# A language-model tower on one core: the layer-norm normalisation moved from VectorE to ScalarE

**Trace summary.** One profiled execution on the slowest core, in us unless ns is written; L12 is line 12 of the kernel. 1 busy time (PEld: TensorE's weight loads), 2 busy tenths in 40 slices (PEclk: granted clock), 3 DMA queues, 4 the chain that ended last, 5 costly groups with the idle time before them and its releaser, 6 DMA issues.

```text
span 667.1 us, 10988 instructions
## 1 busy us (share of the span) xinstructions
PE 487.1 (73%) x3626; PEld 344.8 (52%) x3626; DVE 477.9 (72%) x868; ACT 324.2 (49%) x535; POOL 214.5 (32%) x270
## 2 busy tenths in 40 slices
PE   2489999999999999988599999996000000029997
PEld 2257777777777777778344444442000000018886
DVE  3585888878888888887735557666799989964442
ACT  0322444444444444432466653345999374238770
POOL 7135777777777777554100000000000000000000
PEclk9677999999999999995799999998555555559999
DMA  7000111111111111000000000000000000010444
GB/s 238 0 18 9 40 36 34 33 32 32 32 32 32 32 32 32 25 18 8 17 0 0 0 1 1 0 0 0 0 0 0 0 0 0 0 63 32 137 145 128
DMA packets 18954, 20.68 MB, mean 31 GB/s; under 512 B 2760, under 2 KB 17648, under 8 KB 18928
## 3 DMA queue, kind: packets, MB, share of 16 engines
q1 hardware_dynamic: 16368, 16.02, 7.4%
q0 software_dynamic: 2560, 4.33, 2.6%
HBM read 11.95 MB, written 8.39 MB: 30 GB/s over the span
## 4 chain that ended last, share of the span: by engine, by line
PE 62%; DVE 16%; issue 14%; ACT 3%; POOL 3%; DVEq 1%; ACTq 0%; POOLq 0%
PE lo_bank L1342 9%; PE scores_ps L1404 4%; PE scores_ps L1409 4%; PE scores_ps L1405 4%; DVE big L1108 4%; PE lo_bank L1327 3%; PE qws_bank L1384 3%; PE scores_ps L1254 2%; PE qws_bank L1335 2%; DVE absmax L1075 2%; PE lo_bank L1273 2%; DVE big L1095 2%; PE scores_ps L1456 2%; PE scores_ps L1457 2%; PE kv_bank L1216 2%
## 5 line engine op out<-in xcount | busy, mean ns | idle before, releaser
L1154 PE MATMUL turn_bank<-ident,maxima 128*1 128x128 f32 (+1 forms) x6 | 1.9, 322 | 132.4 <-DVE maxima L777 130.8
L1033 DVE TENSOR_REDUCE absmax<-big (+3 forms) x34 | 56.2, 1657 | 26.4 <-ACT big L565 26.2
L1154 PEld LDWEIGHTS turn_bank<-ident,maxima 128*1 128x1 f32 (+1 forms) x6 | 0.5, 80 | 133.7 <-DVE maxima L777 131.7
L1342 PEld LDWEIGHTS lo_bank<-big 128*128 128x128 f32 x512 | 64.8, 205 | 0.0
L1342 PE MATMUL lo_bank<-big 128*128 128x33 f32 x512 | 64.6, 283 | 0.0
L549 POOL TENSOR_TENSOR onorm<-meansq,minus_half 128x8 f32<-128x8 f32 x32 | 52.8, 1651 | 24.9 <-DVE meansq L993 24.9
L565 ACT ACTIVATE big<-scores_ps 128x512 f32 (+1 forms) x64 | 34.7, 597 | 47.2 <-DVE quant L1057 32.3
L1075 DVE TENSOR_REDUCE absmax<-big 128x1 f32<-128x1536 f32 (+1 forms) x32 | 55.8, 1747 | 1.2 <-DVE big L1095 0.8
L565 ACT ACTIVATE big<-kv_bank,scales 128x256 f32<-128x256 f32 x64 | 26.8, 470 | 46.9 <-PE kv_bank L1220 46.9
L901 DVE TENSOR_SCALAR big<-big,meanvar,rstd 128x256 f32 (+1 forms) x64 | 39.1, 610 | 14.2 <-POOL rstd L555 8.1
L565 ACT ACTIVATE big<-turn_bank 128x256 f16<-128x256 f32 (+1 forms) x96 | 29.8, 339 | 32.4 <-PE turn_bank L1303 15.6
(11 more groups left out here) (214 smaller groups left out, 1462.7 us busy)
## 6 DMA issues: line engine op xcount, KB each, us to landing
h_kept<-big SPq DMA_DIRECT2D x32, 128.0 KB
xregion<-h_kept SPq DMA_DIRECT2D x8, 512.0 KB, 4.0
out_h<-xregion SPq DMA_DIRECT2D x16, 256.0 KB, 2.3
xregion<-in_L_ffn_w_up SPq DMA_DIRECT2D x1, 768.0 KB, 5.6
xregion<-in_L_ffn_w_gate SPq DMA_DIRECT2D x1, 768.0 KB, 7.8
xregion<-in_L_ffn_w_down SPq DMA_DIRECT2D x1, 768.0 KB, 9.6
big<-in_L_tok_base_weight,idx_slot POOLq DMA_INDIRECT x32, 2.9
big<-in_L_tok_lora_A,idx_slot POOLq DMA_INDIRECT x32, 2.3
```

The lines of the kernel that those rows point to most:

```text
L1033: dve.tensor_reduce(absmax[:, at(n * MF + k, piece)], big[:, at(n * GF + k * GW, piece * GW)].rearrange("p (m n) -> p m n", m=piece), AX.X ...
L1342: last = pe.matmul(lo_bank[:, h * DV:(h + 1) * DV], probs[:, c % 2, h % HG, h // HG], v_ring[:, c % GT, h], start=False, stop=(h == H - 1) ...
```

**Old kernel.**

| quantity | before |
|---|---|
| median of 3 runs | 664.18 us (663.76 to 669.6) |
| span of the profiled execution | 667.1 us |
| busy over the span: PE / DVE / ACT / POOL | 73% / 72% / 49% / 32% |
| busy from 182.5 to 248 us (65.5 us, 8 tiles): PE / DVE / ACT / POOL | 63.62 / 52.93 / 27.73 / 50.87 us |
| granted TensorE clock in that stretch | 1.00 |

**Task.**

```python
def _layernorm(x, axis=-1, eps=1e-05):
    m = jnp.mean(x, axis=axis, keepdims=True)
    v = jnp.var(x, axis=axis, keepdims=True)
    return (x - m) / jnp.sqrt(v + eps)
...
    h = _L0_tok_ref(x, L0_tok_base_weight, L0_tok_lora_A, L0_tok_lora_B)   # gather + rank-8 LoRA term
    h = h + _L0_attn_ref(_layernorm(h, axis=-1), L0_attn_Wq, L0_attn_Wk, L0_attn_Wv, L0_attn_Wo, L0_attn_norm_w)
    h = h + _L0_ffn_ref(_layernorm(h, axis=-1), L0_ffn_w_gate, L0_ffn_w_up, L0_ffn_w_down)
```

**Modification.** ACT computes `h * rstd + shift` with its Identity function and one scale and one bias per row, where DVE computed `(h - mean) * rstd`. DVE computes `shift = -mean * rstd`, one element per row. Both layer norms change. In ACT's order of work the second norm stands before the copy of the turned k, the first norm after that copy and before the copy of the state product. TensorE and POOL are unchanged.

```diff
+        shift = sb("shift", [P, 2, 2])
...
+        shift_ready = sem("shift_ready")
+        shift2_ready = sem("shift2_ready")
...
+            def normed(g, c, which, dst, ready, done):
+
+                tile_wait(act, ready, g, c)
+                act.activation(dst[:, c % 2:c % 2 + 1], h_all[:, at(g * GT + c, 1), :], ACT.Identity,
+                               bias=shift[:, c % 2, which:which + 1], scale=rstd[:, c % 2, which:which + 1]
+                               ).then_inc(done, 1)
+
             def iteration(g, u):
...
                     copy(lora_t[0:R, c % 2], turn_bank[0:R, KD * P:KD * P + P]).then_inc(lora_t_ready, 1)
+                c = u - 4
+                if due(g, c):
+                    normed(g, c, 1, xn2, shift2_ready, xn2_ready)
                 c = u
                 if due(g, c):
 
                     tile_wait(act, k_turned, g, c)
                     copy(qkt_ring[:, c % GT, NG:2 * NG], two_blocks(kv_bank)).then_inc(k_t_ready, 1)
+                c = u + 1
+                if due(g, c):
+                    normed(g, c, 0, xn, shift_ready, xn_ready)
                 c = u - 2
                 if due(g, c):
 
@@ -895,12 +911,11 @@
-            def normed(g, c, which, dst, ready, done):
+            def shifts(g, c, which, ready, done):
 
                 tile_wait(dve, ready, g, c)
-                dve.tensor_scalar(dst[:, c % 2:c % 2 + 1], h_all[:, at(g * GT + c, 1), :],
-                                  meanvar[:, c % 2, which, 0:1], rstd[:, c % 2, which:which + 1],
-                                  ALU.subtract, ALU.mult).then_inc(done, 1)
+                dve.tensor_scalar(shift[:, c % 2, which:which + 1], meanvar[:, c % 2, which, 0:1],
+                                  rstd[:, c % 2, which:which + 1], -1.0, ALU.mult, ALU.mult).then_inc(done, 1)
...
-                    normed(g, c, 1, xn2, rstd2_ready, xn2_ready)
+                    shifts(g, c, 1, rstd2_ready, shift2_ready)
...
-                    normed(g, c, 0, xn, rstd_ready, xn_ready)
+                    shifts(g, c, 0, rstd_ready, shift_ready)
```

**After the run.** The kernel now needs 2.7% more time.

The changed kernel took 683.71 us (median of 4 runs, 682.26 to 684.32) beside 666.73 us for the kernel before (663.76 to 669.6). The ratio is 1.0274, 95% interval 1.022 to 1.0329: slower. The median of the kernel before is that of four runs here; a fourth run of 669.29 us moved it from the 664.18 us of the first three, which the prediction started from. The profiled execution of the changed kernel took 682.26 us, with a span of 680.4 us.

A forecast was written before the change was run, and what follows sets the result against it. TensorE, busy nearly all of each tile, and the loops feeding it were taken as the bound. A loop of about 8.8 us against 8.19, partly hidden, gave 0.45 us x 32 = 14 us: 678 us, range 666 to 688.

The forecast's parts named there:

- relieving DVE is worth little: Attention pipeline: TensorE is busy nearly all of each 8.19 us tile, so the about 1.3 us removed from DVE is off the path.
- One reading under it: DVE in the kernel before: after xn normalisation comes a score mask with slack, then a wait for ACT's squares.
- ScalarE's program order: ACT, attention tile: xn normalisation stands before the state copy, which ends near 245.9 us rather than 244.41, delaying POOL's state operations.
- a loop of 8.8 us: Late state operations, pow, o_n, transposes, lora product, next L938 and its statistics to the next shift: about 8.8 us against 8.19.
- a part that would hide in TensorE's queue: Some of the 0.6 us a tile hides in TensorE's queue, where o_n came early; 0.45 us a tile was taken.
- DVE's small work behind the squares: Attention tile: only the later squares were priced here, at 0.2 us, ending near 246.3 us rather than 246.12.
- the road that the prediction had worked out: Late state copy delays POOL's two state operations; the pow ends near 249.15 us rather than 248.57, delaying the next lora add.
- the later squares: ACT, attention tile: squares queue behind the shift and end near 246.3 us rather than 246.12, alone costing 0.2 us.
- ScalarE's price: ACT's xn normalisation, about 245.05 to 245.45 us, priced as its other 128x256 operations at 0.39 us.
- The other half: The xn2 normalisation on ACT fits into an idle stretch of that engine.
- The way to the other side: Pow waited for the mean square, absorbing the copy's delay; ACT quicker, DVE's low part earlier: 0.1 us a tile, 661 us.

**Why the prediction was right, and where its steps were off.**

**What bounds the kernel.** The prediction held that TensorE's queue and the loops feeding it set the pace of the attention stage, and that relieving DVE is worth little. Right. With the state copy alone put back ahead of the normalisation, DVE was busy 452.1 us against 477.9 and the kernel took 666.89 us, 1.0021 of before (0.9982 to 1.0059). One reading under it was off: in the kernel before, DVE did not wait for ScalarE's squares after the score mask. The squares ended at 246.12 us, the score mask at 246.17, and DVE's next operation had started at 246.15. That wait came only with the change, 0.72 us a tile.

**The main cause.** The kernel became slower because ScalarE's copy of the state product was put behind a normalisation that waits for a late input. The prediction named this, ScalarE's program order: the normalisation of xn stands before the copy of the state product and waits for a shift that exists only late, so GpSimd's state operations run late. Right, and this is shown. In the changed kernel the copy started 3.30 us after the lora add of its tile instead of 1.74, GpSimd's mask 3.74 instead of 2.40, and a tile took 0.64 us longer (35.71 against 33.16 us for four). Swapping the two operations on ScalarE, with everything else of the change kept, gave all of it back: 33.18 us for four tiles. Making the copy late in the kernel before, with no work moved, took 673.23 us, 1.0127 of before (1.0054 to 1.02).

**The sum.** The prediction had the copy end 1.5 us late (measured, against the lora add: 1.54), the pow end 0.6 us late (0.77), and a loop of 8.8 us (8.86). It then took off a part that would hide in TensorE's queue, and came to 0.45 us a tile, 14 us, 678 us from the 664.18 us known then. Measured were 0.64 us a tile and 683.71 us, 17.0 us over the kernel before. The part taken off was about right: 0.6 less 0.45 is 0.15 us, and the tile grew by 0.13 us less than the pow's end moved. The term that was mis-sized is DVE's small work behind the squares, given 0.2 us: the mean square ended 0.76 us later (5.33 us after the lora add, not 4.57). With most of that taken away (the denominator written to PSUM, mean square at 4.67) the pow ended 0.62 us late and a tile was 0.41 us longer than before. So the road that the prediction had worked out is worth about what it said, and the rest came over a road that it had not seen.

**The road the prediction missed.** It gave the later squares 0.2 us and let DVE's mean square follow at its old speed. The squares were in fact only 0.11 us later. But DVE's two eight-element operations fell beside GpSimd's mask and add and took 0.534 and 0.457 us, not 0.172 and 0.168, together 0.65 us. Behind them DVE makes the low part of xn, and the wait of TensorE's weight loads for that grew from 0.25 to 0.74 us a tile; its matmuls on the low part came 0.49 us later after the lora add. In most tiles of the changed kernel this wait, and not the one for the pow as predicted, ended last: TensorE waited for the low part in all of 18 tiles, and for the attention output behind the pow in 4. With the denominator written to PSUM, that operation took 0.17 us in the middle of the mask and the wait fell to 0.18 us, and a tile became 0.23 us shorter (34.79 against 35.71 us for four). The rest stayed, since the pow behind the two state operations, the road that the prediction did name, decides then: DVE waited 0.45 us for it in each tile. What the low part's road would cost with the pow's taken away was not measured. The page "SBUF — State Buffer" of the Trainium skill, section "Who interferes with whom", states that a DVE instruction with two SBUF inputs contends with a GpSimd instruction that reads SBUF, and that the later one is blocked until the first ends; the mean square (249.17 to 249.63, beside an add that ended at 249.61) agrees.

**ScalarE's price.** ScalarE's normalisation was priced at 0.39 us like ScalarE's other operations of that width, and took 0.60. This alone costs nothing: with the copy put back ahead of it, it took 0.60 us as well, and the kernel was as fast as before; in the slow order it is 0.2 us of the copy's lateness. The page "ScalarE: Activation LUTs" of the Trainium skill, section "What ACT_TABLE_LOAD costs", gives an ACTIVATE 186 ns, 0.833 ns an element, and about 93 ns for each per-row operand: with two of them and 256 elements an estimate of 585 ns, and the trace agrees (584 to 603 ns).

**The other half.** The prediction held that the second norm (xn2, for the feed-forward part) fits into an idle stretch of ScalarE. Right: with that half alone on ScalarE the four-tile stretch was 33.18 us, and the kernel took 669.81 us, 1.0031 of before (0.9985 to 1.0077).

**The way to the other side.** The prediction's strongest argument for no loss was that the pow waited for the mean square, so that a late copy would be absorbed. The pow did have 0.69 us of such slack before; a copy 1.56 us late, for which GpSimd's mask moved 1.34 us against the lora add, used it up and more. Nor was ScalarE quicker than priced, and DVE's low part started 0.57 us later after the lora add, not earlier.

**What to carry to other kernels.**

When an operation moves to an engine with idle time, the question is not whether it fits but what stands behind it in that engine's order while it waits for its input. Put it behind everything that is ready earlier: here one swap on ScalarE was worth 17 us of 684. Then list what the delayed operations will run beside, as DVE's did beside GpSimd's here, and price them from a row where two such operations overlap. The profile before had one: DVE's normalisation took 0.84 us beside GpSimd's mask, and 0.45 us elsewhere in the same tile. And if two roads of nearly one length lead to the next step, undoing one of them gives back only part.

**What the runs showed of the hardware.**

- DVE operations of eight elements a row, with their operands in SBUF, were held until the GpSimd operation beside them ended: the denominator took 0.53 us in the changed kernel and 0.27 us where the mask started 0.37 us earlier, instead of 0.17, and the mean square 0.46 us in both. Their ends came 0.02 to 0.04 us after the mask's or the add's. The GpSimd operations themselves kept their 0.74 to 0.75 us.
- The same `tensor_scalar` with its output in PSUM ran through the mask in 0.17 us. DVE's reduction of 256 elements (one SBUF input) kept 0.41 us, in every kernel here.
- DVE's 128x256 normalisation took 0.84 us in the kernel before, where it started 0.05 us after the mask, and 0.41 us in the kernel before with the state copy made late, where GpSimd was idle beside it (from 247.18 to 248.13 us). In the kernel before it ended 0.16 us after the mask: less than its own length, so it was not wholly held back.
- DVE saved little busy time: 25.4 us of normalisation went, yet it was busy only 8.1 us less. With ScalarE's order alone put back, so that nothing was held, it was busy 452.1 us instead of 469.8. A held operation is counted as busy.
